# Norm statistics taken in the stage before, and projections unrolled over four PSUM banks

**Profile.** The page is one execution under the profiler, slowest core; times in us unless marked ns, Lnnn a source line. Parts: engine busy times, 40 slices in busy tenths (PEclk is TensorE's granted clock), DMA queues, the critical chain, the costliest instruction groups (busy, mean ns, idle before and its releaser), DMA issues. The chain is left out here.

```text
span 3255.1 us, 58172 instructions
## 1 busy us (share of the span) xinstructions
PE 2553.2 (78%) x21348; PEld 1652.8 (51%) x21348; DVE 2229.9 (69%) x5653; ACT 1249.7 (38%) x2228; POOL 926.1 (28%) x1324
## 2 busy tenths in 40 slices
PE   2997376999705498997989587885799999769962
PEld 1443264666503357885556343444565555546651
DVE  6897754666457755775677678978665555777678
ACT  1786444333102313112356545772222222226621
POOL 3442370110170251113565227860000000034200
PEclk9999698999856699998999797997899999889986
DMA  4331364222233127665621022100100000011001
GB/s 112 109 128 46 121 237 160 79 78 79 94 91 109 39 99 250 224 234 180 208 66 41 11 91 66 42 18 2 62 20 1 1 1 1 6 39 47 21 8 57
DMA packets 158159, 266.80 MB, mean 82 GB/s; under 512 B 22635, under 2 KB 106137, under 8 KB 151876
## 3 DMA queue, kind: packets, MB, share of 16 engines
q1 hardware_dynamic: 131204, 186.97, 17.2%
q0 software_dynamic: 17904, 76.23, 6.9%
q10 hardware_dynamic: 8784, 0.04, 0.2%
HBM read 175.25 MB, written 88.34 MB: 81 GB/s over the span
## 5 line engine op out<-in xcount | busy, mean ns | idle before, releaser
L1379 ACT ACTIVATE l2e_hf<-l2e_H 128x512 f32<-128x512 f32 x208 | 124.3, 597 | 375.5 <-PE l2e_H L1335 375.5
L695 DVE TENSOR_REDUCE l0a_mx<-l0a_S 128x2 f16<-128x512 f32 x256 | 168.3, 688 | 24.1 <-PE l0a_S L529 23.4
L1415 DVE CAST l2e_hh<-l2e_hf 128x512 f16<-128x512 f32 x208 | 88.8, 427 | 126.6 <-ACT l2e_hf L1379 111.5
L691 DVE CUSTOM_DVE_ANT_0 l2s_masked<-l2s_S,l2s_mq 128x128 f32<-128x128 f32 (+1 forms) x512 | 153.2, 349 | 19.7 <-PE l2s_S L529 19.3
L228 POOL TENSOR_TENSOR l3in_n_rstd<-l3in_n_sq,all_mhalf 128x8 f32<-128x8 f32 x4 | 6.9, 1725 | 553.5 <-SPq L304 547.1
L644 ACT ACTIVATE l0a_pf<-l0a_ST 128x512 f32<-128x512 f32 x256 | 146.6, 602 | 45.3 <-PE l0a_ST L543 45.1
L1335 PE MATMUL l2e_H<-l2o_hi,l2e_w 128*128 128x512 f16 x576 | 151.7, 382 | 15.0 <-DVE l2e_w L1391 15.0
L1379 ACT ACTIVATE l0e_hf<-l0e_H 128x512 f32<-128x512 f32 x128 | 76.4, 597 | 206.1 <-PE l0e_H L1335 206.1
L1335 PE MATMUL l2e_H<-l2e_hh,l2e_w 128*128 128x512 f16 x640 | 155.1, 379 | 0.0
L1335 PE MATMUL l1e_H<-l1b_hi,l1e_w 128*128 128x256 f16 (+1 forms) x936 | 145.2, 275 | 7.9 <-DMA l1e_w<-packed,all_second_weight_row 7.9
L1417 DVE TENSOR_TENSOR l2e_hl<-l2e_hf,l2e_hh 128x512 f16<-128x512 f32 x208 | 144.1, 693 | 7.2
(11 more groups left out here) (722 smaller groups left out, 7405.2 us busy)
## 6 DMA issues: line engine op xcount, KB each, us to landing
l0e_wf<-in_L_ffn_w SPq DMA_DIRECT2D x16, 1024.0 KB, 7.4
rows<-l0a_zeros SPq DMA_DIRECT2D x16, 640.0 KB, 6.1
l1u_rb<-rows SPq DMA_DIRECT2D x20, 512.0 KB, 5.5
results<-l1e_y SPq DMA_DIRECT2D x39, 256.0 KB, 3.7
l0a_kv<-in_ctx SPq DMA_DIRECT2D x16, 512.0 KB, 4.3
rows<-l0a_zeros SPq DMA_DIRECT2D x16, 512.0 KB, 5.0
l0d_p_cx<-in_ctx SPq DMA_DIRECT2D x16, 512.0 KB, 6.3
l0u_rb<-rows SPq DMA_DIRECT2D x16, 512.0 KB, 5.1
```

The costliest lines, as they stand in the source:

```text
L691: m = nc.vector.tensor_tensor_reduce(masked[n % 2][u][:, 0:key_to[u]], ps[:, s_at[u]:s_at[u] + key_to[u]], mq[:, S - key_to[u]:S], 1.0, -3 ...
L695: m = nc.vector.tensor_reduce(mx[h % 2][:, :, i], ps[:, :].rearrange("p (u k) -> p u k", u=TB), AX.X, ALU.max)
L1379: nc.scalar.activation(hf[q % 4][0:fn, :], pair_of(q, lay)[0][0:fn, :], lay.func, scale=1.0 / WS).then_inc(acted, 1)
L1415: nc.vector.tensor_copy(high, v).then_inc(hi_done, 1)
```

**Old kernel.**

| | before |
|---|---|
| median time, 3 runs | 3258.28 us |
| the profiled execution's own time | 3256.8 us |
| its span | 3255.1 us |
| TensorE busy | 2553.2 us (78%) |
| VectorE busy | 2229.9 us (69%) |
| ScalarE busy | 1249.7 us (38%) |
| GpSimd busy | 926.1 us (28%) |
| stretch of norm `l1gn`, `l2m`, `l2k`, `l3in`, `l3g` in the windows read | 34, 43, 44, 34, 20 us |
| stretch of projection `l1i`, `l2w`, `l3b`, `l3w` | 44, 33, 35, 47 us |

**Task.**

```python
x = x + L0_xattn(ctx, ln(x)); x = x + L0_ffn(ln(x))          # 16-head attention; 8 experts with a capacity
x = x + L1_xattn(ln(x), ctx); x = x + L1_ffn(ln(x))          # rms norm, projection + depooling; gated experts
x = x + L2_xattn(ctx, ln(x)); x = x + L2_ffn(ln(x))          # 8-head attention; self attention and 4 experts
x = x + L3_xattn(ctx, ln(x)); x = x + L3_ffn(ln(x))          # projected 8-head attention; fp8 projection
# inside L2_ffn:  h = rms(x) * w;  x = x + attention(h) @ wo.T;  ... experts(rms(x) * w2)
```

**Change tried.**

1. A class `Moments` takes `bn_stats` of a tile as soon as the stage that finishes `x` has written it, `bn_aggr` one tile later, and the root of a quarter on GpSimd. It is put into `linear_stage` (three times), into the 8-head attention `l2a` and into the last expert of `l2e`.
2. The five norms `l1gn`, `l2m`, `l2k`, `l3in`, `l3g` are built with `given=True`: they apply these, and take only the last quarter's root themselves.
3. `linear_stage` is unrolled, has four PSUM banks instead of two, and keeps one VectorE operation a tile for the result. The second one goes to GpSimd ahead of the matmul (`prepare`: `l1i`, `l3w`), to GpSimd behind it (`after`: `l2w`) or to ScalarE (`finish`: `l3b`).
4. The packing of four experts' weights moves from `l1i` into the stage ahead of it, `l1n`.

```diff
+class Moments:
+    def tile(self, dve, t):
+        self.nc.vector.bn_stats(self.stats[:, t, :], self.src[:, t, :]).then_inc(self.stats_done, 1)
+        if t:
+            self.gather(dve, t - 1)
+    def gather(self, dve, t):
+        nc = self.nc
+        dve.wait_ge(self.stats_done, t + 1)
+        nc.vector.bn_aggr(self.mv[:, t, :], self.stats[:, t, :]).then_inc(self.mv_done, 1)
+        if t % self.GQ < self.GQ - 1:
+            return
...
+            nc.vector.tensor_scalar(self.sq[:, g], self.mv[:, g, 1], LN_EPS, None, ALU.add
+                                    ).then_inc(self.root_in[0], 1)
...
+    def root(self, pool, q, which=0):
+        g = self.quarter(q)
+        pool.wait_ge(self.root_in[which], q + 1)
+        self.nc.gpsimd.tensor_tensor(out=(self.rstd, self.rstd2)[which][:, g], in0=(self.sq, self.sq2)[which][:, g],
+                                     in1=self.g.mhalf[:, 0:self.GQ], op=ALU.pow).then_inc(self.roots[which], 1)
...
 class Norm:
...
     def on_vector(self, dve, before=lambda dve, q: None, after=lambda dve: None):
+        if self.given is not None:
+            self.apply(dve, 0)
+            self.second(dve, 3)
+            self.apply(dve, 1)
+            self.lo_parts(dve, 0)
+            self.apply(dve, 2)
+            self.lo_parts(dve, 1)
+            self.apply(dve, 3)
+            self.lo_parts(dve, 2)
+            self.lo_parts(dve, 3)
+            return
...
 # attention_stage (l2a): GpSimd, then VectorE, in each slot j, i
+                    if moments is not None and i == 0 and j >= 15 and j % 8 == 7 and j // 8 < Norm.NQ + 1:
+                        moments.root(pool, j // 8 - 1)
...
+                    if moments is not None and j >= 6 and j % 2 == 0 and i in (2, 3):
+                        b = (j - 6) // 2
+                        dve.wait_ge(o_done, 2 * b + 2)
+                        moments.tile(dve, b * TB + i - 2)
...
 # experts_stage (l2e), VectorE, behind the sum of a row
+                            if moments is not None and un.n == NE - 1 and row:
+                                dve.wait_ge(added, t)
+                                moments.tile(dve, row - 1)
...
 # linear_stage
-        ps = [[st.ps(f"ps{s}{i}") for i in range(2)] for s in range(len(spans))]
+        ps = [st.ps(f"ps{i}") for i in range(4)]
...
+                for t in range(NT if finish is not None else 0):
+                    act.wait_ge(posted, t + 1)
+                    finish(act, t)
...
+                for t in range(NT if prepare is not None else 0):
+                    prepare(pool, t).then_inc(prepared, 1)
+                    if moments is not None and t % Norm.GQ == 7 and t // Norm.GQ:
+                        moments.root(pool, t // Norm.GQ - 1)
+                for t in range(NT if after is not None else 0):
+                    pool.wait_ge(posted, t + 1)
+                    after(pool, t)
...
-                tiles(pe, tile)
+                for t in range(NT):
+                    if t >= 4:
+                        pe.wait_ge(posted, t - 3)
...
+                for t in range(NT):
+                    dve.wait_ge(multiplied, t + 1)
+                    if prepare is not None:
+                        dve.wait_ge(prepared, t + 1)
+                    post(dve, t, ps[t % 4][:, 0:cols]).then_inc(posted, 1)
+                    if moments is not None and t:
+                        dve.wait_ge(posted, t)
+                        moments.tile(dve, t - 1)
...
 # combine_stage (l1n): SyncE behind the fetches, VectorE in the loop over gathered rows n, ScalarE ahead of the norm
+                if pack is not None:
+                    pack.begin_move(sp)
+                    pack.load(sp, 0)
+                    pack.load(sp, 1)
+                    for e in range(pack.experts):
+                        pack.store(sp, e)
+                        if e + 2 < pack.experts:
+                            pack.load(sp, e + 2)
+                    pack.end_move(sp)
...
+                        if pack is not None and n % 8 == 2 and 8 < n <= 8 * pack.experts + 2:
+                            pack.lo_part(dve, n // 8 - 1)
...
+                for e in range(pack.experts if pack is not None else 0):
+                    pack.hi_part(act, e)
...
 # l1i: the second sum, ahead of the matmul, on GpSimd
-                return nc.vector.tensor_tensor(at_tile(g.x, t), at_tile(g.x, t), at_tile(deps, t), ALU.add)
+            def prepare(pool, t):
+                return nc.gpsimd.tensor_tensor(out=g.x[:, t, :], in0=g.x[:, t, :], in1=deps[:, t, :], op=ALU.add)
...
 # l2w: behind it, on GpSimd
+                def after(pool, t):
+                    nc.gpsimd.tensor_tensor(out=g.x[:, t, :], in0=g.x[:, t, :], in1=xin[:, t, :], op=ALU.add)
...
 # l3b: behind it, on ScalarE
+            def finish(act, t):
+                nc.scalar.activation(q[:, t, :], q[:, t, :], ACT.Copy, scale=live[:, t:t + 1])
...
 # l3w: ahead of it, on GpSimd
+                def prepare(pool, t):
+                    return nc.gpsimd.tensor_tensor(out=g.x[:, t, :], in0=g.x[:, t, :], in1=held[2][:, :], op=ALU.add)
```

More of the change, by code:

```diff
@@ L110, in place @@
     def place(self, st):
-        self.stats, self.mv = st.sb("n_stats", [P, NT, 6]), st.sb("n_mv", [P, NT, 2])
-        self.sq, self.sq2, self.rstd, self.rstd2 = (st.sb(n, [P, NT]) for n in ("n_sq", "n_sq2", "n_rstd", "n_rstd2"))
+        if self.given is None:
+            self.stats, self.mv = st.sb("n_stats", [P, NT, 6]), st.sb("n_mv", [P, NT, 2])
+            self.sq, self.sq2, self.rstd, self.rstd2 = (st.sb(n, [P, NT])
+                                                        for n in ("n_sq", "n_sq2", "n_rstd", "n_rstd2"))
+        else:
+            self.stats, self.mv, self.sq, self.sq2, self.rstd, self.rstd2 = self.g.moments
         self.stats_done, self.mv_done, self.step = st.sem("n_stats_done"), st.sem("n_mv_done"), st.sem("n_step")
@@ L134, in then, with rooted @@
         dve.wait_ge(self.step, self.n)
+    def rooted(self, eng, q, which=0):
+        if self.given is None:
+            eng.wait_ge(self.roots[which], q + 1)
+        elif q == self.NQ - 1:
+            eng.wait_ge(self.roots[which], 1)
     def statistics(self, dve, q):
@@ L226, in root @@
             g = slice(q * self.GQ, (q + 1) * self.GQ)
-            pool.wait_ge(self.root_in[which], q + 1)
+            if self.given is None:
+                pool.wait_ge(self.root_in[which], q + 1)
+            elif which == 1:
+                pool.wait_ge(self.root_in[which], 1)
             self.nc.gpsimd.tensor_tensor(out=(self.rstd, self.rstd2)[which][:, g],
@@ L232, in on_pool @@
     def on_pool(self, pool, before=lambda pool, q: None):
+        if self.given is not None:
+            self.root(pool, 0, 3)
+            self.root(pool, 1, 3)
+            return
         before(pool, 0)
@@ L514, in _ @@
                         add(j - 4)
+                    if moments is not None and i == 0 and j >= 15 and j % 8 == 7 and j // 8 < Norm.NQ + 1:
+                        moments.root(pool, j // 8 - 1)
+                    if moments is not None and i == 0 and j >= 17 and j % 8 == 1 and j // 8 < Norm.NQ + 1:
+                        moments.root(pool, j // 8 - 2, 1)
             @block.tensor
@@ L737, in _ @@
                         divide(j - 4)
+                    if moments is not None and j >= 6 and j % 2 == 0 and i in (2, 3):
+                        b = (j - 6) // 2
+                        dve.wait_ge(o_done, 2 * b + 2)
+                        moments.tile(dve, b * TB + i - 2)
+                    if moments is not None and i == 1 and j >= 16 and j % 8 == 0:
+                        moments.second(dve, j // 8 - 2)
+                if moments is not None:
+                    moments.gather(dve, NT - 1)
 def load_stage(nc, g, io):
@@ L1121, in __init__, with experts_stage @@
         self.src, self.dst, self.cols, self.rows = src, dst, cols, rows
-def experts_stage(nc, g, name, hi, lo, c, experts, rows_out=None, packed=None, send=None, bias=None):
+def experts_stage(nc, g, name, hi, lo, c, experts, rows_out=None, packed=None, send=None, bias=None, moments=None):
     NSTG, STG, CUT = 3, 2048, 512
@@ L1216, in experts_stage @@
             send.place(st)
+        if moments is not None:
+            moments.place(st)
         if bias is not None:
@@ L1289, in _ @@
                     send.send(nc, pool)
+                for q in range(Norm.NQ - 1 if moments is not None else 0):
+                    moments.root(pool, q)
                 if bias is not None:
@@ new lines, in _, with __init__, place, then @@
+                if moments is not None:
+                    dve.wait_ge(added, NE * tiles)
+                    moments.tile(dve, NT - 1)
+                    moments.gather(dve, NT - 1)
+class Moments:
+    def __init__(self, nc, g, src, kind="ln", double=False):
+        self.nc, self.g, self.src, self.kind, self.double = nc, g, src, kind, double
```

(112 more changed lines are left out.)

133 lines of the change are left out of this document (34 added, 99 removed).

**Forecast.** VectorE was taken to bound the serial norm stages and, with the two-bank hand-over, pace the projections. 62 + 13 + 5 + 10.5 - 3 - 2 - 7 = 78.5 us gained, so 3180 us, range 3160 to 3207.

**Outcome.** The kernel after takes 3180.64 us (median of 8 runs, 3179.98 to 3189.38); the kernel before, run beside it, takes 3257.38 us (8 runs, 3252.08 to 3260.61). By the medians that is 76.7 us less.

A forecast was written before the change was run, and what follows sets the result against it.

The forecast's parts named there:

- Norms as serial stretches of VectorE: Five norm stages: VectorE bounds each; without statistics 12.5 us gained apiece, less for the last, 62 us together.
- Statistics nearly free in the attention: 8-head attention: TensorE busy 157.96 of 160 us, VectorE 119.61, so the added statistics fit; 3 us charged.
- the experts' tail: End of the experts' stage, which takes on statistics for the next norm: 2 us charged.
- The way to end slower: Attention: GpSimd's sums fall behind its copies, about 6 us per sequence, 16 times, reach TensorE; about 3276 us; slower 0.04.
- Projections paced by VectorE and by the hand-over of two PSUM banks: The projections' pace is set by VectorE's work and the two-bank hand-over; gains of 13, 5 and 10.5 us, last nothing.
- First projection from 44 to 31 us: First projection: second sum and packed weights leave, statistics come in, about 0.95 us a tile; gains 13 us.
- Projection before the second experts: The 33 us projection, paced by VectorE and the two-bank hand-over: gains 5 us.
- the norm behind it: Norm ahead of the four experts: without its statistics on VectorE the serial stage gains 12.5 us.
- Projection ahead of the third attention: The 35 us projection keeps one VectorE pass and becomes TensorE's: about 24.5 us, gaining 10.5.
- Last projection: The last projection is TensorE's already: nothing gained.
- Packing behind the 4096 KB load: Gathering stage: VectorE's first packing step waits behind a load landing after 20.3 us, holding up gathers; about 7 us lost.

**Why the prediction came out right, and where its terms were off.**

The forecast was 3180 us, the time before less 78.5 us, a sum of seven gains and losses; 76.7 were measured. **The main cause is that the mean and variance of five norms left serial stretches of VectorE and went into the stages ahead of them, three of which had room: with the statistics alone put back into the norms the kernel took 3227.3 us, so they are worth 46.7 of the 76.7 us. The second cause is the second operation of each tile that left VectorE in the projections: with it alone put back, the kernel took 3208.1 us, 27.5 us more.** The two need not add up to the total exactly, since both act on the same projections. Four PSUM banks instead of two (3184.8 us with two) and the move of the packing (3182.2 us with it back in the projection) brought nothing that these runs show.

- Norms as serial stretches of VectorE, 12.5 us each: right for four of the five. The norm ahead of the gated experts went from 34 to 23 us, and putting the statistics back made it 35 us long, with 29.5 of VectorE. Behind attention, experts and the last projection the move brought 12.5, 10.8 and 11.3 us net, and behind the first two projections, which the statistics slow, 4.9 and 5.8.
- Statistics nearly free in the attention, because TensorE bounds it and VectorE had 40 of 160 us left: right. They put 10.8 us more on VectorE there, TensorE stayed busy 156.6 of 160 us, and the whole attention became 1.7 us longer (3 were charged). In the experts' tail 1.2 us (2 charged), but that is no more than noise: from the routing's first matmul to the experts' last it is 543.5 us, against 542.2 before and 543.4 with the statistics put back into the norms.
- The way to end slower, VectorE waiting in the attention for GpSimd's sums, 6 us for each of 16 sequences: it didn't happen; the 1.7 us are the bound on it.
- Projections paced by VectorE and by the hand-over of two PSUM banks: the first half is shown, for the first two projections, by the 27.5 us of the second operation put back. The hand-over is not: with two banks and one VectorE operation a tile the kernel took 3184.8 us, and no run had two banks with two operations.
- First projection from 44 to 31 us: 31 measured, right in size and partly by luck. The tile takes 0.72 us of VectorE, less than the 0.95 that had been counted: single steps overlap their neighbours. 32 tiles of 0.72 us are only 23 us. The rest is mainly a start that the forecast did not price: in the first 4 us TensorE, idle for 5.1 us just before, is granted 0.50 of its clock (1.2 GHz), and the first tiles come 1.28 us apart. TensorE, at a mean granted clock of 0.83, is busy 25.5 of the 31 us. Its own statistics cost 5 us of matmul time here, inside the gain that was counted for it.
- Projection before the second experts, 5 us, and the norm behind it, 12.5: 17.5 together; measured 15.4, with 1 us of it from the stage ahead, and split otherwise. The matmuls gained 9 us and the norm only about 5.4. The stage now ends with GpSimd, 32 sums of 0.69 us and three roots of 1.65, where the forecast saw none of GpSimd's work; and the norm then stood 6.10 us for a gain vector that its own stage loads, which the statistics had hidden. With that vector loaded earlier, the wait was gone and the gap between the two stages' matmuls shrank by 4.7 us, though the kernel's time, 3180.1 us, does not show it.
- Projection ahead of the third attention, 10.5 us, by keeping one VectorE pass: the size was right (9.6), the reason only half. With both passes on VectorE, but the loop unrolled and four banks, the stretch took 33.1 us and not 31.7: all but 1.4 us of the gain was there with nothing taken off VectorE. Which of unrolling and banks brought it isn't settled: no run took either away with both passes on VectorE.
- Last projection, nothing to gain: right.
- Packing behind the 4096 KB load, 7 us lost: the mechanism was right, the term too small. The row of gathers with their sums took 12.5 us longer. VectorE stood 9.45 us for the first packed weight, and GpSimd 7.88 us behind it; with the big load issued last, both waits were gone, and 5.1 us of 12.5 came back. The cost that the forecast left out is contention: a packing step of 2.42 us on VectorE holds what GpSimd runs beside it. In the kernel after, two gather issues take 2.03 and 2.98 us instead of 0.95 and a root 3.02 instead of 1.64, together 4.5 us; with the big load last all four steps meet a gather, which takes 2.62 to 3.00 us, together 7.1 us.

The Trainium skill, page "SBUF — State Buffer", section "Who interferes with whom", states one rule for this: VectorE and GpSimd share a port pair, and it is a lock that one of them holds, not a division of bandwidth. The trace agrees, with the 2.64 us of a gather issue that ended 0.82 us after the packing step beside it.

So the total was closer than its parts, and that is luck: the attention side, the first projection and the first norm together came in some 6 us better than forecast, the gathering stage 7.5 us worse, and the second projection with its norm 2 us worse.

**What to carry to other kernels.**

Statistics that a stage needs at its start are best taken by the stage that makes its input, where another engine bounds that stage: behind TensorE's stages that brought 11 to 12.5 us for a norm of 20 to 43 us, behind stages that VectorE or GpSimd end only 5 to 6. When a serial piece is taken away, look at what it covered (here a load of 6.10 us) and at what now ends last (here GpSimd's sums). Work moved into "idle" time of VectorE is not free if GpSimd sits on the critical path there: price the collision in the rows of both engines, not from the busy share of one. The kernel took the same time with the four packing steps in either stage, and in both GpSimd worked beside VectorE.

**What the runs showed of the hardware that was not expected.**

GpSimd's sums, issued back to back, sometimes held off a VectorE operation through several of them, and sometimes only through one. In the first projection of the kernel after a VectorE operation on 8 elements a partition normally takes 0.17 us; the timeline shows it once while GpSimd was idle and twice beside a train of sums (VectorE first, then GpSimd):

```profile
1017.50 0.17 DVE L1537 TENSOR_SCALAR all_m_sq<-all_m_mv 128x8 f32<-128x8 f32 x1
...
1023.51 0.70 DVE L1537 TENSOR_SCALAR all_m_sq<-all_m_mv 128x8 f32<-128x8 f32 x1
...
1030.05 1.93 DVE L1537 TENSOR_SCALAR all_m_sq<-all_m_mv 128x8 f32<-128x8 f32 x1
...
1019.36 5.51 POOL L2933 TENSOR_TENSOR all_x<-all_x,l1x_deps 128x256 f32<-128x256 f32 x8
...
1026.44 5.50 POOL L2933 TENSOR_TENSOR all_x<-all_x,l1x_deps 128x256 f32<-128x256 f32 x8
```

The second train of 8 sums, 0.69 us each, ends at 1031.94; the small operation, begun at 1030.05, ends at 1031.98. The first train ends at 1024.87, but the operation begun at 1023.51 ends at 1024.21, ahead of the last sum: it got in behind one sum. In the second projection an operation is held to the end again:

```profile
2209.62 2.17 DVE L1532 TENSOR_TENSOR all_m_sq<-all_m_mv 128x8 f32<-128x8 f32 x1
...
2206.25 5.49 POOL L2830 TENSOR_TENSOR all_x<-all_x,l2o_xin 128x256 f32<-128x256 f32 x8
```

Here they end at 2211.79 and 2211.74. With the packing put back into the first projection, its steps of 2.42 us got into such a train too: one took 2.96 us in the middle of eight sums that took 7.70. Beside the trains of the kernel after VectorE's statistics and its sums out of PSUM keep their usual 0.42 and 0.39 us. The Trainium skill, page "SBUF — State Buffer", section "SBUF: two separate sides", has the shared port pair held for one whole instruction by whichever engine began first. By that the operation would have waited at most 0.69 us; the 0.70 and 2.96 us agree with it, the 1.93 and 2.17 us differ from it, and no run here shows why GpSimd kept going through several instructions in these two and not in the others. The two operations are 1.8 and 2.0 us longer for it; what that costs the kernel is not shown.

The other direction is the gather issue held by a packing step: an instruction that only issues a transfer was stretched from 0.95 to as much as 3.00 us, each time to 0.82 or 0.83 us behind the end of VectorE's step.
